# Keys and values projected into the banks of the weighted sums, another order of bursts, and five output projections with three turns in the last two steps

## The diff under test

Keys of batch b+2 go to bank 4 and values to bank 5, behind the copy and the inversion of the batch before. Bursts take other pairs in another order: the row burst 1 comes first in a step, score burst 0 behind the keys; row burst 3 is split, each half with its own bias. The turned maxima go to bank 7, and their copy stands behind two weight chunks and the next batch's first row maxima. Output projections 0 to 4 and turns 0 to 2 lie in the last two steps; the ternary form of chunk 14 moves behind gate unit 0, that of chunk 15 from unit 1 to unit 2. The diff, cut to its core:

```diff
--- before.py
+++ after.py
@@ -38,10 +38,10 @@
 
 
 UNIT_CHUNK = {5: 16, 9: 17, 11: 18, 13: 19, 15: 20, 17: 21, 19: 22, 21: 23}
-SIGN_UNIT = {1: 15} | UNIT_CHUNK
+SIGN_UNIT = {0: 14, 2: 15} | UNIT_CHUNK
 SUM_UNIT = {n + 1: m for n, m in SIGN_UNIT.items()}
-UNIT_OUT = {0: 4, 2: 5, 6: 6}
-UNIT_ADD = {0: 4, 3: 5, 7: 6}
+UNIT_OUT = {2: 5, 6: 6}
+UNIT_ADD = {3: 5, 7: 6}
 UNIT_NORMALISE = {0: 3, 2: 4, 4: 5, 8: 6}
 UNIT_TURN = {1: 3, 3: 4, 5: 5, 9: 6}
 UNIT_LOW = {2: 3, 4: 4, 6: 5, 10: 6}
@@ -159,8 +159,8 @@
         PV, DEN = 4, 5
         Q_BANK = (0, 1, 2, 3, 0, 1, 0, 6)
         K_FIRST, V_FIRST = (6, 0), (7, 1)
-        OUT_BANK = (7, 0, 1, 1, 6, 7, 6)
-        TURN_BANK = (0, 0, 6, 5, 4, 5, 4)
+        OUT_BANK = (4, 5, 1, 0, 0, 7, 6)
+        TURN_BANK = (1, 1, 1, 5, 4, 5, 4)
         SUMS, RMS_BANK, PROJ_BANK = 4, (5, 0), (6, 7, 1, 2, 3, 4, 5)
 
         x_in = [sem(f"x_in{t}") for t in range(NT)]
@@ -296,13 +296,14 @@
                 pool.wait_ge(mx_read, row_pairs(b + 1, 1, 0))
                 quantize_rest(2 * b - 1)
                 weigh(b - 1)
-            invert_deviation(0)
+            for t in range(3):
+                invert_deviation(t)
             weigh(B - 2)
-            for t in range(1, 4):
-                invert_deviation(t)
+            invert_deviation(3)
+            invert_deviation(4)
             weigh(B - 1)
-            for t in range(4, NT):
-                invert_deviation(t)
+            invert_deviation(5)
+            invert_deviation(6)
 
             def invert_rms(half):
                 cols = rms[:, HALF_TILES[half][0]:HALF_TILES[half][-1] + 1]
@@ -381,46 +382,45 @@
                                ACT.Copy, scale=UP).then_inc(x2_hi, 1)
 
             def step(b):
-                if b + 2 < B:
-                    copy_keys(b + 2)
-                exp(b, 0, 0, B23)
-                exp(b, 0, 1, B67)
-                if b:
-                    copy_sums(b - 1)
                 if b % 2 == 0:
                     act.wait_ge(w_in[b // 2], 16)
                 double_abs(2 * b)
+                if b:
+                    copy_sums(b - 1)
+                if b + 2 < B:
+                    copy_keys(b + 2, 4)
+                exp(b, 0, 0, B23)
+                exp(b, 0, 1, B01)
                 double_abs(2 * b + 1)
-                exp(b, 1, 0, B23)
-                exp(b, 1, 1, B01)
+                exp(b, 1, 0, B01)
+                copy_means(2 * b, B23)
+                exp(b, 1, 1, B67)
                 if b + 2 < B:
-                    copy_values(b + 2)
-                copy_means(2 * b, B67)
-                copy_means(2 * b + 1, B23)
-                exp(b, 2, 0, B67)
-                exp(b, 2, 1, B01)
+                    copy_values(b + 2, 5)
+                copy_means(2 * b + 1, B01)
+                exp(b, 2, 0, B23)
+                exp(b, 2, 1, B67)
 
             for b in range(B - 1):
                 step(b)
 
             last = B - 1
+            double_abs(14)
+            copy_sums(last - 1)
             exp(last, 0, 0, B23)
             exp(last, 0, 1, B67)
-            copy_sums(last - 1)
-            double_abs(14)
+            x2_high(0)
+            double_abs(15)
+            x2_high(1)
             exp(last, 1, 0, B23)
             exp(last, 1, 1, B67)
-            double_abs(15)
+            x2_high(2)
             exp(last, 2, 0, B23)
             exp(last, 2, 1, B67)
-            x2_high(0)
             copy_means(14, B23)
             copy_sums(last)
             copy_means(15, B67)
-            x2_high(1)
             act.wait_ge(w_in[KD], 16)
-            double_abs(16)
-            x2_high(2)
 
             def gate(n):
                 half = n // KH
@@ -575,41 +575,40 @@
             maxima(0, 3, B67, B45)
             split_max(0)
             copy_max(0, 2)
-            maxima(1, 0, B23, B01)
+            maxima(1, 0, B01, B23)
 
             def step(b):
                 maxima(b + 1, 1, B01, B23)
-                maxima(b + 1, 2, B01, B67)
+                maxima(b + 1, 2, B67, B01)
                 if b:
                     invert(b - 1)
+                maxima(b + 1, 3, B67, B23)
+                split_max(b + 1)
                 if b == B - 2:
                     add_attention(0)
-                maxima(b + 1, 3, B01, B23)
-                split_max(b + 1)
-                copy_max(b + 1, 1)
                 quantize_signs(2 * b)
                 quantize_value(2 * b)
-                if b + 2 < B:
-                    maxima(b + 2, 0, B23, B01)
-                quantize_rest(2 * b)
+                if b == B - 2:
+                    add_attention(1)
                 quantize_signs(2 * b + 1)
                 quantize_value(2 * b + 1)
+                if b + 2 < B:
+                    maxima(b + 2, 0, B01, B23)
+                quantize_rest(2 * b)
+                copy_max(b + 1, 7)
 
             for b in range(B - 1):
                 step(b)
+            add_attention(2)
             normalise(0)
+            invert(B - 2)
+            normalise(1)
+            add_attention(3)
+            x2_low(0)
+            normalise(2)
             quantize_rest(13)
-            invert(B - 2)
-            add_attention(1)
-            add_attention(2)
-            normalise(1)
-            x2_low(0)
-            add_attention(3)
-            normalise(2)
-            quantize_signs(14)
             x2_low(1)
-            quantize_value(14)
-            quantize_rest(14)
+            add_attention(4)
             x2_low(2)
             invert(B - 1)
 
@@ -741,13 +740,17 @@
                     pe.matmul(pair[at][0:S, k, 0:NKEY], q_all[strip, b, r * S:(r + 1) * S], k_sb[strip, b % 3, :],
                               start=True, stop=False)
 
+            def row_bias(b, r, p, at):
+                for k in range(2):
+                    g = 2 * p + k
+                    rows = slice(DH * g, DH * g + XROWS)
+                    last = pe.matmul(pair[at][0:S, k, 0:NKEY], q_bias[rows, b % 2, r * S:(r + 1) * S],
+                                     k_bias_v[rows, b, :], start=False, stop=True)
+                last.then_inc(mx_done, 1)
+
             def row_biases(b, r, *at):
-                for g in range(G):
-                    rows = slice(DH * g, DH * g + XROWS)
-                    last = pe.matmul(pair[at[g // 2]][0:S, g % 2, 0:NKEY], q_bias[rows, b % 2, r * S:(r + 1) * S],
-                                     k_bias_v[rows, b, :], start=False, stop=True)
-                    if g % 2:
-                        last.then_inc(mx_done, 1)
+                for p in range(2):
+                    row_bias(b, r, p, at[p])
 
             def score_products(b, c, p, at):
                 for k in range(2):
@@ -863,127 +866,133 @@
             turn_max(0, 2)
             pe.wait_ge(q_copied, 5)
             queries(6)
+            pe.wait_ge(q_copied, 7)
+            row_products(1, 0, 0, B01)
             pe.wait_ge(max_copied, 1)
-            row_products(1, 0, 0, B23)
-            pe.wait_ge(q_copied, 7)
-            row_products(1, 0, 1, B01)
-            row_biases(1, 0, B23, B01)
+            row_products(1, 0, 1, B23)
+            row_biases(1, 0, B01, B23)
             pe.wait_ge(mx_read, row_pairs(0, 3, 0))
             queries(7)
             pe.wait_ge(gm_in, 16)
 
             def step(b):
                 more, nxt = b + 2 < B, b + 1
-                if more:
-                    if b:
-                        pe.wait_ge(exp_done, score_pairs(b - 1, 2, 0))
-                    keys(b + 2)
                 pe.wait_ge(mx_read, row_pairs(nxt, 0, 0))
-                score_products(b, 0, 0, B23)
-                if b == 0:
-                    pe.wait_ge(q_copied, 2 * R)
-                if more:
-                    pe.wait_ge(k_copied, b + 3)
-                else:
-                    pe.wait_ge(exp_done, score_pairs(b - 1, 2, 0))
-                score_products(b, 0, 1, B67)
-                pe.wait_ge(max_in[b % 2], max_uses(b))
-                score_biases(b, 0, B23, B67)
-
+                row_products(nxt, 1, 0, B01)
                 pe.wait_ge(mx_read, row_pairs(nxt, 0, 1))
-                row_products(nxt, 1, 0, B01)
-                pe.wait_ge(exp_done, score_pairs(b, 0, 0))
                 row_products(nxt, 1, 1, B23)
                 row_biases(nxt, 1, B01, B23)
                 if b:
+                    pe.wait_ge(exp_done, score_pairs(b - 1, 2, 1))
                     weighted_values(b - 1, 2)
                     weight_sums(b - 1, 2)
+                    pe.wait_ge(max_copied, b + 1)
+                else:
+                    pe.wait_ge(q_copied, 2 * R)
+                row_products(nxt, 2, 0, B67)
                 pe.wait_ge(mx_read, row_pairs(nxt, 1, 0))
-                row_products(nxt, 2, 0, B01)
-                pe.wait_ge(exp_done, score_pairs(b, 0, 1))
-                row_products(nxt, 2, 1, B67)
-                row_biases(nxt, 2, B01, B67)
-
-                pe.wait_ge(mx_read, row_pairs(nxt, 1, 1))
```

(121 more changed lines are left out.)

## The computation

```python
# x (8, 112, 512), ctx (8, 375, 512); 16 query heads, 4 key heads of 32
Q = (layernorm(x) @ Wq) / sqrt(32);  K = ctx @ Wk;  V = ctx @ Wv
scores = einsum('bqghd,bkgd->bghqk', Q, K) + slope[head] * (key - query)
scores = where(mask, scores, most_negative)
w = softmax(scores, axis=-1)
x = x + einsum('bghqk,bkgd->bqghd', w, V).reshape(b, q, 512) @ Wo
# feed-forward, hidden 2048; ternary weights by groups of 64
gate, up = split(layernorm(x) @ ternary_quant(w_gate_up).T)
h = silu(gate) * up
x = x + rms_norm(h) @ ternary_quant(w_proj).T
# ternary_quant: scale = mean|w| of 64; q = clip(round(w / scale), -1, 1) * scale
```

## The kernel as it stood

| | |
|---|---|
| median of three runs | 421.85 us |
| the profiled execution | 421.55 us, span 419.5 us |
| TensorE busy | 389.9 us (93%) |
| VectorE busy | 275.4 us (66%) |
| ScalarE busy | 164.8 us (39%) |
| GpSimd busy | 50.4 us (12%) |
| chain that ended last | TensorE 69%, issue 13%, VectorE 11%, DMA 3%, ScalarE 2% |
| mean granted clock of TensorE | 0.98 of full speed |

### One profiled run, no edit

How to read it: one execution, slowest core, us unless ns; L and a number is a source line. 1 busy time by engine, 2 the same in 40 slices (tenths; PEclk the granted TensorE clock), 3 DMA queues, 4 the chain that set the end, 5 groups by cost and what they waited for, 6 DMA issues and landing times.

```text
span 419.5 us, 5811 instructions
## 1 busy us (share of the span) xinstructions
PE 389.9 (93%) x2304; PEld 188.3 (45%) x2304; DVE 275.4 (66%) x466; ACT 164.8 (39%) x240; POOL 50.4 (12%) x47
## 2 busy tenths in 40 slices
PE   7689998999999998989899969999999999989796
PEld 2544543634454544343333335656544444444242
DVE  0801423387877777786988476678997788879701
ACT  1141113435453545364535343426745255524200
POOL 0320020004050504041411110000000000010000
PEclk9699999799999999999999989999999999999999
DMA  8975049930202020000000000000000000000101
GB/s 214 313 168 111 0 108 228 224 91 2 75 2 75 0 75 2 1 2 1 2 2 0 2 1 1 2 0 2 0 0 2 0 0 2 2 25 26 52 25 50
DMA packets 13190, 19.77 MB, mean 47 GB/s; under 512 B 1727, under 2 KB 9279, under 8 KB 13163
## 3 DMA queue, kind: packets, MB, share of 16 engines
q1 hardware_dynamic: 9212, 12.52, 9.6%
q0 software_dynamic: 3152, 6.29, 8.2%
q10 hardware_dynamic: 799, 0.60, 0.7%
HBM read 23.78 MB, written 1.84 MB: 61 GB/s over the span
## 4 chain that ended last, share of the span: by engine, by line
PE 69%; issue 13%; DVE 11%; DMA 3%; ACT 2%; SPq 1%; POOLq 0%; POOL 0%; DVEq 0%
PE pair L1001 14%; PE pair L725 7%; PE pair L741 6%; PE pair L732 6%; PE pair L756 6%; PE pair L803 6%; PE pair L1027 5%; PE pair L718 4%; PE pair L782 4%; PE pair L790 4%; DVE row_max L488 3%; DMA wv_sb<-wv 3%; PE pair L797 2%; DVE wqo L653 2%; PE pair L762 2%
## 5 line engine op out<-in xcount | busy, mean ns | idle before, releaser
L1001 PE MATMUL pair<-x2t,w_sb 128*128 128x384 f16 (+1 forms) x512 | 101.2, 356 | 3.3 <-DVE x2t L563 3.3
L488 DVE TENSOR_REDUCE row_max<-pair 112x2 f32<-112x750 f32 x64 | 57.1, 935 | 66.5 <-PE pair L747 66.5
L1001 PEld LDWEIGHTS pair<-x2t,w_sb 128*128 128x128 bf16 x512 | 50.4, 99 | 52.5 <-issue 4.1
L359 ACT ACTIVATE e_sb<-pair 125x896 f32<-125x896 f32 x48 | 41.4, 915 | 29.4 <-PE pair L762 29.4
L741 PE MATMUL pair<-k_sb,q_all 32*112 32x375 f32 x256 | 35.4, 514 | 7.0 <-ACT e_sb L359 5.4
L756 PE MATMUL pair<-q_all,k_sb 32*125 32x448 f32 x192 | 38.4, 588 | 2.8 <-DVE row_max L488 2.8
L430 ACT ACTIVATE ffn_f<-pair 128x384 f32<-128x384 f32 (+1 forms) x32 | 17.2, 538 | 44.5 <-PE pair L1001 44.4
L370 ACT ACTIVATE w_scale<-pair 128x1024 bf16<-128x1024 f32 x24 | 24.4, 1018 | 21.7 <-PE pair L797 21.7
L725 PE MATMUL pair<-wv_sb,ctx_sb 128*125 128x128 f32 x192 | 27.9, 312 | 3.7 <-DMA wv_sb<-wv 3.7
L725 PEld LDWEIGHTS pair<-wv_sb,ctx_sb 128*125 128x125 f32 x192 | 26.3, 222 | 8.3 <-DMA wv_sb<-wv 4.3
L732 PE MATMUL pair<-xo_t,wqo 128*128 128x448 f32 x64 | 25.4, 547 | 0.8 <-ACT xo_t L346 0.8
(11 more groups left out here) (96 smaller groups left out, 486.5 us busy)
## 6 DMA issues: line engine op xcount, KB each, us to landing
ctx_sb<-ctx_t SPq DMA_DIRECT2D x8, 750.0 KB, 5.1
w_sb<-w_gu POOLq DMA_DIRECT2D x4, 1024.0 KB, 11.2
w_sb<-w_proj POOLq DMA_DIRECT2D x1, 2048.0 KB, 26.2
x_sb<-x SPq DMA_DIRECT2D x7, 256.0 KB, 10.6
out<-wqo SPq DMA_DIRECT2D x7, 256.0 KB, 2.0
wqo<-wq SPq DMA_DIRECT2D x1, 1024.0 KB, 13.0
wqo<-wo SPq DMA_DIRECT2D x1, 1024.0 KB, 15.0
q_bias<-max_sb SPq DMA_DIRECT2D x32, 1.8 KB
```

The lines of the kernel that those rows point to most:

```text
L359: act.activation(e_v[:, c, 2 * p:2 * p + 2, :], pair[at][0:KC, :, 0:RS], ACT.Exp).then_inc(exp_done, 1)
L488: dve.tensor_reduce(row_max[:, 2 * p:2 * p + 2, r], pair[at][0:S, :, 0:NKEY], AX_X, ALU.max) \
L1001: last = pe.matmul(bank[to][:, 0:cols], w_gu_v[:, j, c, col:col + P], x2t[:, part, c, at:at + cols], start=(c == 0 and part == 0), stop=(c ...
```

## Expected

The prediction took TensorE to bound the kernel where the change acts. From 421.85 us it took 5 us for the batches and 7 us for the last two steps, and added 1 us: about 411 us, range 407 to 416.

## Timing with the edit

The edit saved 5.8% of the run time.

The kernel after took 396.75 us (median of four runs, 396.01 to 397.43) beside 421.49 us for the kernel before: a ratio of 0.942, 95% interval 0.939 to 0.944.

What follows compares the result with a forecast made beforehand.

Steps and rivals of the forecast that it cites:

- TensorE stands still twice: Steady batch of 22.15 us: idle 0.84 us at a score burst, 0.28 us at a row-maximum read; batch should take about 21.3 us.
- the splitting of the one row burst: Last row burst of a batch, split in halves each with its own bias: estimated cost 0.2 to 0.4 us a batch.
- Step 0 was counted as a steady batch: Batches: about 21.3 us each for 22.15, taken over six batches as 5 us less.
- 7 us less: Last two steps: output projections and turns between the exponentials' bursts fill nearly all idle time and half-clock loss before gate units.
- The weight chunk moved behind gate unit 0: VectorE behind gate unit 0: a chunk of about 4.2 us, with reciprocal and addition, delays unit 5 by about 1 us.
- The case against a gain: VectorE's chain closes each batch at over 22.5 us, early gate units wait for the chunk: about 425 us; slower, chance 0.04.

## Afterwards

### Why the prediction fell short

The prediction had the right direction and named the right waits (those for exponentials and for VectorE's reads are covered by putting 2 to 3 us of other work ahead of each burst). It had their price wrong, and missed the size by more than a factor of two: 411 us forecast, 396.75 us measured.

The main cause of the gain is that four bursts of scores in each batch no longer wait between their halves: from start to start they took 7.5 us a batch before and take 4.7 us now, where the idle column had shown only 1.12 us to be won. A burst is four matmuls of 32 rows each, which run at the same time in four strips of the array, and takes 1.15 us with its bias. In the kernel before, a wait stood between the first two and the last two; in one such burst the first half ran alone for 0.92 us, and the second, 1.19 us behind it, took 1.14 us again. The profile counts the lone half as busy. The numbers that show it:

- With both waits put ahead of each burst in the old kernel, the idle time of a batch rose from 1.12 to 3.25 us, and the batch by only 0.71 us, to 22.86 us: two thirds of what had been sent early saved nothing. Without its waits that batch is 19.6 us of work; the new kernel's takes 19.95 us. The kernel took 428.0 us for 421.0.
- With VectorE's reads alone shortened in the old kernel, a wait with 0.28 us of visible idle time gave 0.72 us back in each batch, at full clock and without one matmul less. The kernel took 409.4 us.
- With the key projection alone moved behind the burst that it had covered, the new kernel took 417.7 us: 21 of the 24.7 us were gone. A batch at full clock took 22.07 us for 19.95, 2.1 us more for 1.41 us of idle time, with two bursts split again and one whole; later batches took 3.5 to 3.7 us more, as the clock fell in each of them. By my estimate some 9 of the 21 us are the clock: 1.6 us in each of four batches, and 2.6 in step 0, where the keys took 5.37 us for 2.79.

The Trainium skill says in "TensorEngine Tiling (Array Packing)", section Key Properties, that different tiles can load weights and multiply in parallel. By that, a burst takes its longest strip's time; the traces agree, with a whole burst at 1.15 us and a lone second half at 1.14 us. In "Perfetto Trace Analysis", at its beginning, it says, of judging how close a kernel is to its roofline, that "matmul busy time (the `TensorMatrix` row) is a bad metric, because matmuls are pipelined". The trace agrees that busy time is no measure of the work, here because of the lone halves: busy time in steps 1 to 5 fell from 105.1 to 97.3 us with the same matmuls at the same clock.

Point by point:

- A batch was priced by its idle time: "TensorE stands still twice", 0.84 and 0.28 us, and a batch should take 21.3 us. This is the step that failed. It took the idle column for all that can be won, and it priced the splitting of the one row burst that the change splits (as a cost of 0.2 to 0.4 us; row burst 3 takes 1.98 us for 0.99, a wait of 0.21 us in it, so it is 1.0 us) without pricing the four bursts that were split before and are now whole. The batch takes 19.95 us for 22.15, and the five batches of steps 1 to 5 give 11.0 us in place of about 4.
- Step 0 was counted as a steady batch, 0.85 us. It gave 5.5 us. In the old kernel the granted clock was 0.63 of full speed from 69.4 to 78.7 us (the levels are 2.4 and 1.2 GHz), behind idle times of 0.83 and 0.90 us, so that the values of that batch took 5.06 us for 2.8. With VectorE's short reads that fall was gone. One gap of 1.96 us put into step 0 of the new kernel brought no fall in the profiled run. Which of the waits the fall hangs on is not shown.
- "7 us less" in the last two steps: 9.6 us. The 3.3 us ahead of the first gate unit and the 1.4 us of half clock in it are gone, as forecast. With turns 0 to 2 and output projection 4 alone moved back to the end, the kernel took 405.35 us; its profiled run, of 400.6 us, had 4.1 us of idle time again. The sum counted the idle time there and not the bursts that waited between their halves, which the last full batch step has as well; what share of the missing 2.6 us they are was not measured by itself.
- The weight chunk moved behind gate unit 0, with the reciprocal and an addition there, was to cost 1 us: the stage from there to the end takes 2.1 us more. TensorE waits up to 1.47 us ahead of the next group means, for an addition that stands on VectorE behind a chunk. Another 0.46 us, ahead of a turn, is not the chunk's, as the tile waited for was written before it. The rest was not located.
- The case against a gain, in which VectorE's chain would close each batch at over 22.5 us and the kernel take 425 us, didn't come: VectorE is busy 85.4 us of the 99.7 us of steps 1 to 5, and the late copy of the maxima is there in time.

The start of the launch was 1.3 us shorter in the profiled run of the new kernel, in code that is the same; the first context tile was waited for 0.93 us and not 2.08, and none of this is put down to the change.

### What to carry to other kernels

When small matmuls share the array, look for bursts that a wait splits: take the time from the first half's start to the next work, and compare it with a whole burst. The idle column shows only what is left of the wait when the lone half has ended; here 1.12 us, where the waits are 3.25 us long. Put the longest independent block (projection, values) directly ahead of the burst whose inputs come last, and free the banks for it first, and then send the whole burst at once; the order of issue within it made no difference.

### What the runs showed of the hardware that was not expected

- Products and biases of a burst overlap in either order: products 0, bias 0, products 1, bias 1 took 1.05 us (107.28 to 108.33), against 1.04 us with both biases last.
- The length of the idle time ahead of it does not tell whether the clock falls. With the keys behind score burst 0 (1.13 and 0.28 us of idle time a batch), the key projection ran in step 0 at 0.50 of full speed, behind 0.40 and 0.93 us of idle time, and took 5.37 us; in step 1 it took 2.80 us at full clock, behind 0.28 and 1.13 us; and in each step from 2 on it ran at 0.61 to 0.64 and took 4.3 to 4.5 us. With 3.25 us a batch in four pieces it fell in one of the steady batches (24.50 us for 22.86). Gate unit 0 of the kernel before, behind 0.68 and 3.30 us, ran at 0.63. With one gap of 1.96 us in a busy stretch, and with 1.41 and 1.72 us close together ahead of the gate units, it stayed at full speed in the profiled runs. What decides is open.
